# A mixture-of-experts block on one core: units of half sets, a shorter head, and part of the last stage woven into the tile steps

## The edit

Tiles are laid out by halves (half n holds tiles 4n to 4n+3). Units become halves 0-2, 3-5 and 6-7; slot numbers are made in four batches (halves 0-1, 2, 3-5, 6-7). The slot tiles stay 85, in 43 steps. In the head, the tile tables of units 1 and 2 and the gates move into early tile steps, weight residues are made in more pieces, and 24 transposes of the identity run on TensorE ahead of the first tile step. For halves 0 to 3 the gate scaling, adds, sums, centring and squares stand in tile steps from step 25 on (of half 3 the centring and squares come behind the steps). Deviations and reciprocals of the last stage are taken for several halves at once, and half 0 is scaled on ScalarE rather than inside VectorE's adds.

```diff
-UNIT_SETS = ((0, 1), (2,), (3,))
+HALF_TILES = SET_TILES // 2
+UNIT_HALVES = ((0, 3), (3, 6), (6, 8))
+BATCH_HALVES = ((0, 2), (2, 3), (3, 6), (6, 8))
-UNIT_TILES = tuple(TOPK * SET_TILES * len(sets) + EXP1 - 1 for sets in UNIT_SETS)
+UNIT_TILES = tuple(TOPK * HALF_TILES * (b - a) + EXP1 - 1 for a, b in UNIT_HALVES)
+WARM = 24
+EARLY_HALVES = 4
+STAGE_START = (25, 29, 33, 40)
...
 # GpSimd
-            for s in range(SETS):
-                send(s)
+            for i in range(BATCHES):
+                send(i)
+            for u in range(UNITS):
+                unit_stored(u)
+                a, b = unit_tiles(u)
+                for i in range(a * TOPK, b * TOPK):
                     gather_back(i)
...
 # ScalarE
+            def stage_step(p):
+                for n in range(EARLY_HALVES):
+                    if p in (STAGE_START[n], STAGE_START[n] + 1):
+                        by_gate(n, p - STAGE_START[n])
+                    if p == STAGE_START[n] + 6:
+                        squares(n)
+                if p == PAIRS:
+                    load_table(ACT.Sqrt, 5)
+                    by_gate(4, 0)
+                if p == PAIRS + 1:
+                    by_gate(4, 1)
             for p in range(n + 2):
                 if p + 1 < n:
                     part_x(p + 1)
+                stage_step(p)
                 if p < n:
                     sigmoid(p)
...
+            squares(3)
+            by_gate(5, 0)
+            deviations(0, 4)
+            by_gate(5, 1)
+            squares(4)
+            for n in range(4):
+                copy_rows(n)
+            squares(5)
+            deviations(4, 6)
             load_table(ACT.Exp, 4)
             soften(0)
+            load_table(ACT.Sqrt, 6)
             copy_rows(4)
             both_gates(6)
             copy_top(0)
             squares(6)
+            deviations(6, 7)
...
 # VectorE, head
+            link(half(2))
+            slots_of(0)
+            top_two(1)
+            link(half(3))
+            slots_of(1)
+            unit_counts(0)
+            link(half(4))
+            tile_table(0)
+            link(half(5))
+            top_two(2)
+            link(half(6))
+            slots_of(2)
+            unit_counts(1)
+            link(half(7))
+            top_two(3)
+            w_pieces = 8
+            for i in range(w_pieces):
+                w = slice(i * EXP1 * UP // w_pieces, (i + 1) * EXP1 * UP // w_pieces)
+                dve.wait_ge(hi_ready, i // 2 + 1)
                 nc.vector.tensor_tensor(w1_lo[:, w], w1_raw[:, w], w1_hi[:, w].bitcast(fp32),
                                         ALU.subtract).then_inc(lo_ready, 1)
+                if i == 1:
+                    slots_of(3)
+                    unit_counts(2)
+            for i in range(4):
+                w = slice(i * EXP1 // 2, (i + 1) * EXP1 // 2)
+                nc.vector.tensor_tensor(w2_parts[:, w, 1, :] ...).then_inc(lo_ready, 1)
...
 # VectorE, tile steps
+            def stage_step(p):
+                for n in range(EARLY_HALVES):
+                    for after, piece in ((2, add_first), (3, add_second), (4, sum_channels), (5, centre),
+                                         (7, variance2)):
+                        if p == STAGE_START[n] + after:
+                            piece(n)
             for p in range(n + 2):
                 if p + 1 < n:
                     part_x(p + 1)
+                if p in (1, 2):
+                    tile_table(p)
+                if p in (4, 5, 6):
+                    back_rows(p - 4)
+                if p == 7:
+                    make_gates()
+                stage_step(p)
                 if p < n:
                     gated(p)
...
 # VectorE, last stage
+            centre(3)
+            add_first(4)
+            add_second(4)
+            variance2(3)
+            sum_channels(4)
+            centre(4)
+            normalise(0, 4)
+            add_outputs(5)
+            variance2(4)
+            variance2(5)
+            normalise(4, 6)
             score_max(0)
             choose(0)
             add_outputs(6)
+            pool_rows(0)
             variance2(6)
+            normalise(6, 7)
+            add_unscaled(7)
...
 # TensorE
-            pe.wait_ge(lo_ready, 5)
+            pe.wait_ge(lo_ready, 4)
+            for _ in range(WARM):
+                nc.tensor.transpose(bank[:, 1, 0:P], ident[:, :], ident[:, :])
+            pe.wait_ge(lo_ready, 12)
```

More of the change, by code:

```diff
@@ L20 @@
 UP = 2 * HID
-UNIT_SETS = ((0, 1), (2,), (3,))
-UNITS = len(UNIT_SETS)
-UNIT_OF = tuple(u for s in range(SETS) for u in range(UNITS) if s in UNIT_SETS[u])
+HALF_TILES = SET_TILES // 2
+UNIT_HALVES = ((0, 3), (3, 6), (6, 8))
+BATCH_HALVES = ((0, 2), (2, 3), (3, 6), (6, 8))
+UNITS, BATCHES = len(UNIT_HALVES), len(BATCH_HALVES)
+UNIT_OF_HALF = tuple(u for n in range(2 * SETS) for u in range(UNITS) if UNIT_HALVES[u][0] <= n < UNIT_HALVES[u][1])
+UNIT_OF_BATCH = tuple(UNIT_OF_HALF[first] for first, _ in BATCH_HALVES)
+ENDS_UNIT = tuple(BATCH_HALVES[i][1] == UNIT_HALVES[UNIT_OF_BATCH[i]][1] for i in range(BATCHES))
 REGION = 4096
 UNIT_ROWS = (EXP1 + 1) * REGION
-UNIT_TILES = tuple(TOPK * SET_TILES * len(sets) + EXP1 - 1 for sets in UNIT_SETS)
+UNIT_TILES = tuple(TOPK * HALF_TILES * (b - a) + EXP1 - 1 for a, b in UNIT_HALVES)
 UNIT_START = tuple(sum(UNIT_TILES[:u]) for u in range(UNITS))
@@ L262, in up_banks, with batch_tiles, unit_tiles @@
             return bank[:, 1 + 2 * (p % 2):3 + 2 * (p % 2), :]
-        def set_tiles(ap, s):
-            return ap[:, s * SET_TILES:(s + 1) * SET_TILES]
+        def batch_tiles(i):
+            return tuple(HALF_TILES * n for n in BATCH_HALVES[i])
+        def unit_tiles(u):
+            return tuple(HALF_TILES * n for n in UNIT_HALVES[u])
         def stores_of(buffer, until):
@@ L467, in _, with send @@
             nc.gpsimd.memset(gate_bd[:, :, :], 0.0).then_inc(const_ready, 1)
[L470 to L474, removed]
+            def send(i):
+                pool.wait_ge(half_ready, BATCH_HALVES[i][1])
+                pool.wait_ge(slots_ready, i + 1)
+                for t in range(*batch_tiles(i)):
                     for k in range(TOPK):
@@ L488, in gather_back @@
                 n, b, k = i // (SET_IMG * TOPK), i // TOPK % SET_IMG, i % TOPK
-                t = n // 2 * SET_TILES + 2 * b + n % 2
+                t = n * HALF_TILES + b
                 nc.gpsimd.indirect_dma_start(
-                    back[:, t, k, :], None, slot_rows[UNIT_OF[n // 2]][:, :],
+                    back[:, t, k, :], None, slot_rows[UNIT_OF_HALF[n]][:, :],
                     bass.IndirectOffsetOnAxis(ap=back_i[:, k, t:t + 1], axis=0)).then_inc(back_loaded[n][b // 2], 16)
-            for s in range(SETS):
-                send(s)
[L496 to L499, removed]
+            for i in range(BATCHES):
[4 more added lines that the diff above has]
+                for i in range(a * TOPK, b * TOPK):
                     gather_back(i)
@@ L579, in copy_cross @@
                 nc.scalar.copy(cross[:, p % 2], down_bank[:, :, D:2 * D]).then_inc(cross_ready, 1)
[L581 to L591, removed]
             def by_gate(n, i):
@@ L607, in squares, with deviations @@
                                      ).then_inc(squared, 1)
[L609 to L614, removed]
+            def deviations(a, b):
+                act.wait_ge(var2_ready, b)
+                nc.scalar.activation(dev2[:, a * 16:b * 16], gvar[:, a * 16:b * 16], ACT.Sqrt, bias=eps_col[:, 1:2],
+                                     scale=1.0 / CHAN).then_inc(std2_ready, b - a)
+            def stage_step(p):
[9 more added lines that the diff above has]
+                    by_gate(4, 1)
+            n = PAIRS
+            part_x(0)
+            for p in range(n + 2):
+                if p + 1 < n:
+                    part_x(p + 1)
+                stage_step(p)
+                if p < n:
+                    sigmoid(p)
+                if 1 <= p <= n:
+                    part_h(p - 1)
+                if p >= 2:
+                    copy_cross(p - 2)
             def copy_rows(n):
@@ L702, in _ @@
             squares(7)
-            deviation(7)
+            deviations(7, 8)
             copy_rows(7)
@@ L770, in half, with pick @@
                                             AX.X)
[L772 to L788, removed]
+            def pick(i, k):
+                (a, b), n = batch_tiles(i), batch_tiles(i)[1] - batch_tiles(i)[0]
+                link(nc.vector.tensor_reduce(col[:, k, a:b], ranks[:, a:b], AX.X, ALU.max))
+                return nc.vector.tensor_tensor(hot[:, k, a:b], by_expert(rank8[:, :], n),
+                                               spread(col[:, k, a:b], EXP1), ALU.is_equal)
@@ L800, in slots_of @@
                 with nc.allow_low_precision(reason="one term of each sum is a slot number below 2^24, the others are 0"):
[L801 to L809, removed]
```

(116 more changed lines are left out.)

154 lines of the change are left out of this document (49 added, 105 removed).

## The program it belongs to

```python
x = x + conv_moe(_ln_c(x))
t = _to_tokens(x)
t = t + ffn_moe(_ln_t(t), gate_w, gate_b, weight1, weight2)

# conv_moe, per token row xp[4096, 128]:
topv, topi = top_k(softmax(xp @ router_w), 2)          # 8 experts
h = xp @ w1[e]                                         # 128 -> 512
val, g = split(h); he = val * sigmoid(g)
out += gate[:, e] * (he @ w2[e])                       # 256 -> 128
# ffn_moe: softmax over positions for each of 16 experts, top 8 positions,
# pooled token -> gelu(33 -> 128) -> 32, added back at those positions
```

## Baseline

| | before |
|---|---|
| time, median of 3 runs | 279.63 us (279.44 to 281.62) |
| the profiled execution: its own time, its span | 280.29 us, 278.6 us |
| PE busy | 204.0 us (73%) |
| DVE (VectorE) busy | 187.7 us (67%) |
| ACT (ScalarE) busy | 143.6 us (52%) |
| POOL (GpSimd) busy | 139.6 us (50%) |
| chain that ended last | PE 59%, DVE 17%, POOL 13%, issue 6%, DMA 3%, ACT 2% |
| mean granted TensorE clock | 0.871 |

### Profiler output for the unedited kernel

The page is one execution under the profiler, slowest core; times in us unless marked ns, Lnnn a source line. Parts: engine busy times, 40 slices in busy tenths (PEclk is TensorE's granted clock), DMA queues, the critical chain, the costliest instruction groups (busy, mean ns, idle before and its releaser), DMA issues.

```text
span 278.6 us, 4777 instructions
## 1 busy us (share of the span) xinstructions
PE 204.0 (73%) x1378; PEld 169.8 (61%) x1378; DVE 187.7 (67%) x433; ACT 143.6 (52%) x320; POOL 139.6 (50%) x180
## 2 busy tenths in 40 slices
PE   2966332000799999999999999999812652999995
PEld 2856222000589889889898898898712221756861
DVE  1698997950269756757667667667569989967442
ACT  4534463200246556556566565565567879465501
POOL 7817777887777772000057777777617760000000
PEclk9999755555599999999999999999995696699999
DMA  7996953301524444333345455543311120000404
GB/s 236 251 221 153 278 170 118 104 28 60 156 86 138 147 145 122 86 86 86 95 117 149 133 147 142 149 135 107 105 46 48 51 55 1 0 1 2 151 0 151
DMA packets 42005, 31.03 MB, mean 111 GB/s; under 512 B 8044, under 2 KB 36732, under 8 KB 41980
## 3 DMA queue, kind: packets, MB, share of 16 engines
q1 hardware_dynamic: 37752, 22.32, 29.1%
q0 software_dynamic: 4096, 8.40, 10.4%
q10 hardware_dynamic: 132, 0.02, 0.0%
HBM read 15.63 MB, written 15.07 MB: 110 GB/s over the span
## 4 chain that ended last, share of the span: by engine, by line
PE 59%; DVE 17%; POOL 13%; issue 6%; DMA 3%; ACT 2%; SPq 0%; DVEq 0%; POOLq 0%
POOL slot_x L476 13%; PE bank L1195 10%; PE bank L1174 8%; PE bank L1175 7%; PE bank L1176 7%; PE bank L1184 6%; PE bank L1167 4%; PE bank L1197 4%; PE bank L1328 3%; PE bank L1259 2%; DVE gsum L951 2%; DVE xn L952 2%; DVE xn L965 2%; DVE xa L939 2%; PE bank L1081 1%
## 5 line engine op out<-in xcount | busy, mean ns | idle before, releaser
L490 POOL DMA_INDIRECT room<-slot_rows,back_i x64 | 61.3, 958 | 60.2 <-DMA slot_rows<-room 41.3
L476 POOL DMA_INDIRECT slot_x<-xn,slot_i x64 | 67.0, 1047 | 25.2 <-issue 19.2
L884 DVE TENSOR_TENSOR room<-bank,room 128x512 f32<-128x512 f32 x43 | 29.7, 691 | 41.4 <-ACT room L570 41.4
L570 ACT ACTIVATE room<-bank 128x512 f32<-128x512 f32 x43 | 25.7, 597 | 44.8 <-PE bank L1176 43.9
L1195 PE MATMUL bank<-w_parts,hs_hi 128*128 x172 | 45.2, 340 | 1.6 <-DVE room L899 1.6
L1174 PE MATMUL bank<-w_hi,xs_hi 128*128 x86 | 38.8, 452 | 0.0
L1197 PE MATMUL bank<-w_parts,hs_lo 128*128 x172 | 38.5, 224 | 0.0
L1167 PE MATMUL bank<-ident,room 128*128 128x128 f32 x86 | 18.3, 294 | 23.4 <-DMA room<-slot_x 22.4
L1175 PE MATMUL bank<-w_lo,xs_hi 128*128 x86 | 35.0, 408 | 0.0
L1176 PE MATMUL bank<-w_hi,xs_lo 128*128 x86 | 34.9, 405 | 0.0
L1195 PEld LDWEIGHTS bank<-w_parts,hs_hi 128*128 128x128 f32 x172 | 32.6, 189 | 1.9 <-issue 1.9
(11 more groups left out here) (179 smaller groups left out, 365.7 us busy)
## 6 DMA issues: line engine op xcount, KB each, us to landing
room<-slot_x SPq DMA_DIRECT2D x86, 64.0 KB, 1.9
slot_rows<-room SPq DMA_DIRECT2D x86, 64.0 KB
room<-in_L_conv_w_dram SPq DMA_DIRECT2D x4, 512.0 KB, 12.3
out_dram<-room SPq DMA_DIRECT2D x8, 256.0 KB, 2.0
xa<-in_x_dram SPq DMA_DIRECT2D x3, 512.0 KB, 7.2
slot_x<-zeros SPq DMA_DIRECT2D x3, 512.0 KB
slot_x<-zeros SPq DMA_DIRECT2D x24, 64.0 KB
slot_x<-xn,slot_i POOLq DMA_INDIRECT x64, 2.4
```

Source lines behind the costliest of these rows:

```text
L476: nc.gpsimd.indirect_dma_start(slot_x[:, :], bass.IndirectOffsetOnAxis(ap=slot_i[:, k, t:t + 1], axis=0), xn[:, t, :], None).then_inc(x_se ...
L490: nc.gpsimd.indirect_dma_start(back[:, t, k, :], None, slot_rows[UNIT_OF[n // 2]][:, :], bass.IndirectOffsetOnAxis(ap=back_i[:, k, t:t + 1 ...
L570: nc.scalar.activation(sig[:, p % 2], up_banks(p)[:, :, HID:UP], ACT.Sigmoid).then_inc(sig_ready, 1)
L884: nc.vector.tensor_tensor(glu[:, p % 2], up_banks(p)[:, :, 0:HID], sig[:, p % 2], ALU.mult).then_inc(glu_ready, 1)
```

## On the chip

The edit saved 7.0% of the run time.

The changed kernel takes 260.93 us, the median of 4 runs (260.81 to 261.44), against 280.62 us for the kernel before (4 runs, 279.44 to 281.68): a ratio of 0.930, 95% interval 0.925 to 0.935, or 19.7 us less. The profiled execution has a span of 259.0 us against 278.6 us before, 19.6 us less, so the two traces account for the whole gain.

What follows compares the result with a forecast made beforehand. Three stretches in turn set the end: GpSimd's row sends, tile steps full on TensorE, then VectorE until the pooled rows, with TensorE's closing 35 us unchanged. Sum: 279.6 - 10 - 3 + 1.5 - 11 = 257 us, range 251 to 263.

Steps and rivals of the forecast that it cites:

- The head: GpSimd's row sends before the first tile step: 24 sends instead of 32, 11 us less, counted as 10 us.
- The warm-up: Start of the tile steps, at half clock: the warm-up transposes on TensorE should save some 3 us.
- The steps' price: Tile steps, TensorE full: woven pieces of 0.7 us mostly fit idle VectorE and ScalarE; 1.5 us charged for the rest.
- The way to the other side: Tile steps: waits for gathered rows stop TensorE 24 us, kernel about 281 us; chance of slower 0.02.
- The last stage: VectorE's stretch up to the pooled rows: 18 operations lifted out, 12.6 us; 4 us back in waits; net 11 us less.
- The closing part: TensorE's stretch behind the pooled rows: its 35 us stay.

## Afterwards

### Why the prediction was right, and which of its terms were off

The forecast was 257 us with a range of 251 to 263; the kernel takes 260.9 us, 19.7 us less than before. It named the two real causes, and each was shown by undoing it alone.

**Main cause.** The gain rests on two things. First, the tile steps begin 14.2 us earlier (first transpose at 56.0 instead of 70.2 us), because the first unit waits for 24 sends instead of 32; with units of whole sets put back alone the kernel took 272.55 us, 11.6 us more. Second, the adds, sums, centring and squares of three halves and part of a fourth run in the idle time of the tile steps instead of behind them; with this work put back behind the steps alone the kernel took 272.4 us, 11.5 us more. The last stage from the last down projection to the pooled rows went from 39.2 to 28.1 us; without the woven work it took 42.2 us. The two amounts add up to more than the 19.7 us because other parts of the change cost time: the last stage's new order by itself (3.1 us), the first tile steps and the closing part.

**The head: right cause, size too small.** The prediction took 8 of GpSimd's row sends at their mean of 1.39 us, less 1 us because VectorE's weight residues (the low parts of the split weights) would now hold up sends of the first unit, and came to 10 us. The 32 sends end at 66.35 us and not at 65.1 us, so their mean is 1.43 us; that is a small matter. The start moved by 14.2 us. Eight sends at the undisturbed pitch of 1.26 us are 10.1 us. The other 4 us are the opposite of what was feared: before, three sends of the unit were stretched by residues, by 5.4 us together (1.78, 1.97 and 4.48 us instead of 0.96); after, only sends behind the unit are stretched, and by 1.3 us. Against that the first send starts 0.9 us later, one in the unit lasts 0.24 us longer, and the first transpose follows the last send 0.15 us later: 10.1 + 5.4 - 0.9 - 0.2 - 0.15 = 14.2 us. The 0.9 us may be no effect of the change, as with the table load moved (an edit far behind it) the first send came 1.15 us sooner. That cutting the residues into short pieces is part of it was shown by putting the five long ones back: the last two sends of the unit then took 1.96 and 3.42 us, the start moved back by 2.95 us, and the kernel took 264.8 us.

**The warm-up: wrong.** The prediction gave the 24 transposes 3 us. Without them the kernel took 260.8 us, the same. They raised the clock to full at about 52 us, but TensorE then had nothing to do for 2.7 us and the granted clock was back at 0.5 when the first rows came at 56.0 us. The step that failed was to count a raised clock as one that lasts into the work. Where one execution, with the table load moved, had a gap of only 1.96 us, the clock was still full as the rows came, fell all the same within some 2 us, and the time to step 7 was 26.7 us instead of 27.0 to 27.5 us. The clock rises 6.7 us into the steps with the transposes, 6.5 us into them without, and 7.6 us into them in the kernel before.

**The steps' price: right in size for the woven work, wrong for the rest.** The prediction charged 1.5 us for pieces that don't fit. Put back behind the steps, the woven work frees 1.7 us of them, and all of it in the last three: from step 7 to step 42 the kernel takes 103.1 us with the woven pieces and 103.1 us without. In the last three the table load and the gate scaling of half 4 stand in front of ScalarE's copy for the last down projection. With the load moved behind the steps, they got 2.1 us shorter (up to 0.4 us of it may be the clock at their start) and the kernel took 259.0 us. What the prediction put at nothing is the moved head work: 1.8 us went in the first seven steps, to which the tile tables, the rows for the gathers and the gates had been moved from the head; steps 0 to 7 last 21.5 us instead of 19.8 us, also with nothing woven. TensorE waited for VectorE there three times (0.24, 0.60 and 0.45 us, between 65.7 and 70.8 us), and not once in the same steps before; the first two times a tile table, moved there by the change, stood on VectorE right in front of the product that it waited for. All told the steps lost 3.3 us, where warm-up and charge together had said 1.5 us gained. That the first seven steps' loss comes from the moved tables was read from the traces and not tested alone. The way to the other side that was named, woven waits for gathered rows that stop TensorE, did not occur: from step 25 on neither TensorE nor VectorE nor ScalarE waited for a gathered row.

**The last stage: right.** The prediction took 15.1 us of VectorE's work out of the stretch and gave 4 us back in waits, net 11 us; measured 11.1 us. VectorE's waits rose from 1.1 to 5.5 us, by 4.4 us, close to the 4 us allowed for.

**The closing part: missed.** TensorE's last stretch behind the pooled rows was to stay at 35 us; it took 37.4 us instead of 35.0. Half 6's variance now stands behind the pooled rows on VectorE, so ScalarE's deviation and its copy of half 6's rows come late, and TensorE waits 1.03 us for that copy; this costs 1.3 us, as the kernel with units of whole sets and the one with five long residues, which have this wait and a full clock throughout, took 36.3 us. The remaining 1.1 us lie in a stretch in which the granted clock dipped to 0.5 (248 to 250 us) while TensorE was busy. With the variance put ahead of the pooled rows there was neither wait nor dip, and the part took 35.0 us; the kernel's time fell by only 0.7 us, to 260.2 us, as its pooled rows came 2.2 us later in the profiled execution, behind a clock that stayed low for longer ahead of the edit. What brings the dip stays open.

The sum of what was measured is 14.2 - 3.3 + 11.1 - 2.4 = 19.6 us. Against the 22.5 us that the forecast summed up the head brought 4.2 us more, the steps 4.8 us less and the closing part 2.4 us less, net 3 us less; the remaining 1 us of the difference between 257 and 260.9 us is that the kernel before itself measured 280.6 us beside it, and not the 279.6 us that the forecast started from.

### What to carry to other kernels

When a pipelined stage waits for its first batch to be sent, the size of that batch is a direct price of the start: make the first unit small, and keep long instructions of other engines from stretching the sends in it. Idle time of 1 us in every step of a stage bound by another engine is worth having in pieces of 0.7 us, but the last steps are no such place: there the pipeline drains, each copy is awaited, and a table load of 1.28 us comes out whole at the end. A warm-up that ends before the work arrives brought nothing here (260.8 us without it), and one that ended 1.96 us ahead a few tenths at most; one that runs on until the rows come was not tried.

### What the runs showed that was not expected

The longest that a send took went with the duration of VectorE's residues beside it: 1.2 us beside pieces of 0.65 us, 1.65 us beside pieces of 1.0 us, 2.0 us beside 1.15 us, and 3.4 and 4.5 us beside one of 3.8 us. The first two kinds are both of 128x512, so the shape alone doesn't tell; and with the long residues two sends beside pieces of 1.15 us kept their 0.96 us, so it also matters when a send starts. Cutting an operation into pieces cost VectorE little (4.03 us instead of 3.84 us for the last residues) and saved GpSimd most of its wait.

In the changed kernel the granted clock rose at 52.4 us, behind back-to-back small transposes that had run since 48.6 us, and was at 0.50 again from 55.9 us on, while TensorE was idle (53.3 to 56.0 us). In the last stage its low stretches fell at different places in nearly the same programs: behind TensorE's first transposes there it rose after 3.4 us in the changed kernel and after 6.1 us with long residues, and the closing part had a dip to 0.50 in four of eight traces, with TensorE busy before it and in it. That moved single stages by 1 to 2 us, as much as the smallest effects tested here.

The table load took 1.28 us, and the next activation began 0.02 us after it. The Trainium skill, on the page "ScalarE: Activation LUTs", section "What ACT_TABLE_LOAD costs", gives about 1283 ns for the load, which agrees, and about 1380 ns more for a drain, of which the row shows nothing at this place.
